# Query and key parts stored by chunk, and a head's load split into queries and keys

**Profiler page.** How to read it: one execution, slowest core, us unless ns; L and a number is a source line. 1 busy time by engine, 2 the same in 40 slices (tenths; PEclk the granted TensorE clock), 3 DMA queues, 4 the chain that set the end, 5 groups by cost and what they waited for, 6 DMA issues and landing times.

```text
span 5127.0 us, 120060 instructions
## 1 busy us (share of the span) xinstructions
PE 4726.6 (92%) x42756; PEld 2314.2 (45%) x42756; DVE 1301.7 (25%) x2985; ACT 4596.1 (90%) x5018; POOL 42.8 (1%) x76
## 2 busy tenths in 40 slices
PE   3699999999999999999999999999999999999994
PEld 2344444444444444444444444444444444444442
DVE  6114002332114321142212421223211332001125
ACT  0699999999899998999999999999989999899991
POOL 0000000000000000000000000000000000000000
PEclk7899999999999999999999999999999999999996
DMA  3423323334332423333333342433432342332312
GB/s 104 93 51 74 68 40 73 60 94 63 61 62 66 110 40 68 61 82 82 53 66 62 74 93 38 88 59 86 72 53 60 62 111 41 61 60 43 59 29 65
DMA packets 132339, 344.89 MB, mean 67 GB/s; under 512 B 21709, under 2 KB 89752, under 8 KB 118424
## 3 DMA queue, kind: packets, MB, share of 16 engines
q1 hardware_dynamic: 131760, 336.83, 33.6%
HBM read 218.87 MB, written 117.87 MB: 66 GB/s over the span
## 4 chain that ended last, share of the span: by engine, by line
PE 66%; ACT 21%; issue 7%; DVE 3%; DMA 1%; ACTq 1%; SPq 1%; DVEq 0%
PE PO L980 31%; PE S L957 27%; ACT E L545 21%; PE PO L878 2%; PE PO L916 1%; PE PO L871 1%; PE PO L866 1%; PE PO L895 1%; PE PO L869 1%; PE PO L902 1%; DVE DX L719 0%; ACTq L543 0%; DMA QA<-shift_scratch 0%; ACTq L538 0%; DVE XN L613 0%
## 5 line engine op out<-in xcount | busy, mean ns | idle before, releaser
L545 ACT ACTIVATE E<-S 128x1008 f32<-128x1008 f32 x4992 | 4589.9, 1046 | 418.2 <-PE S L957 363.7
L980 PE MATMUL PO<-E,VX 128*32 128x393 f32 (+4 forms) x27136 | 2509.4, 486 | 28.0 <-issue 24.3
L957 PE MATMUL S<-QA,KA 50*128 50x504 f32 (+28 forms) x13120 | 1995.0, 389 | 223.8 <-ACT E L545 96.2
L957 PEld LDWEIGHTS S<-QA,KA 50*128 50x128 f32 x13120 | 1229.4, 185 | 1158.8 <-ACT E L545 822.0
L980 PEld LDWEIGHTS PO<-E,VX 128*32 128x32 f32 x27136 | 767.5, 109 | 1096.4 <-issue 510.8
L781 DVE COPY OB<-PO 128x393 f32<-128x393 f32 x128 | 72.8, 569 | 1344.6 <-PE PO L980 1344.6
L878 PE MATMUL PO<-XNT,WQK 128*128 128x224 f32 x448 | 149.4, 424 | 38.6 <-DVE QB L669 38.0
L669 DVE TENSOR_SCALAR QB<-PO,BQK 128x448 f32<-128x448 f32 (+1 forms) x112 | 76.6, 684 | 356.1 <-PE PO L878 346.0
L719 DVE RECIPROCAL DX<-DX 128x3138 f32<-128x3138 f32 x8 | 158.1, 19765 | 15.8 <-DMA DX<-o_scratch 15.8
L878 PEld LDWEIGHTS PO<-XNT,WQK 128*128 128x128 f32 x448 | 72.9, 200 | 144.9 <-issue 96.7
L630 DVE COPY H<-PO 128x512 f32<-128x512 f32 (+1 forms) x56 | 35.5, 633 | 337.8 <-PE PO L866 337.3
(11 more groups left out here) (80 smaller groups left out, 1135.5 us busy)
## 6 DMA issues: line engine op xcount, KB each, us to landing
QA<-qk_scratch SPq DMA_DIRECT2D x384, 196.1 KB
KA<-qk_scratch SPq DMA_DIRECT2D x384, 196.1 KB
o_scratch<-OB SPq DMA_DIRECT2D x128, 196.5 KB, 1.9
qk_scratch<-PARTS SPq DMA_DIRECT2D x64, 392.5 KB, 3.5
qk_scratch<-PARTS SPq DMA_DIRECT2D x64, 392.0 KB, 4.0
v_scratch<-VRES SPq DMA_DIRECT2D x32, 400.0 KB, 3.1
VH<-v_scratch SPq DMA_DIRECT2D x64, 200.0 KB, 4.1
DX<-o_scratch SPq DMA_DIRECT2D x48, 196.5 KB
```

Source lines behind the costliest of these rows:

```text
L545: nc.scalar.activation(E[:, at:at + UW].rearrange("p (n w) -> p n w", w=BW), S[u % SLOTS][:, :, 0:BW], ACT.Exp, scale=SCALE).then_inc(prob ...
L957: last = nc.tensor.matmul(S[u % SLOTS][0:r, n, at:at + w], KA[par][rows_, kt * P:kt * P + r].bitcast(F32R), QA[par][rows_, q0:q0 + w].bitc ...
L980: last = nc.tensor.matmul(PO[half][32 * j:32 * j + 32, to:to + c1 - c0], VX[par][0:r, kt, :], E[0:r, c0 % EW:c0 % EW + c1 - c0], start=kt ...
```

**Starting point.**

| What | Value |
|---|---|
| Time, median of 3 runs | 5126.05 us (5125.8 to 5131.55) |
| Time of the profiled execution | 5128.83 us |
| Span of the profiled execution | 5127.0 us |
| TensorE matmul busy | 4726.6 us (92%) |
| ScalarE busy | 4596.1 us (90%) |
| VectorE busy | 1301.7 us (25%) |
| Stretch 92 to 103 us: TensorE, VectorE busy | 0.00, 1.32 us |
| Stretch 132 to 143 us: TensorE, VectorE busy | 0.00, 0.89 us |
| Stretch 143 to 168 us: TensorE, VectorE, ScalarE busy | 0.58, 0.00, 0.04 us |
| TensorE's granted clock, mean of the span | 0.97 |

**Computes.**

```python
def tower(x, cls_tok):                                  # x: 8 x 3 x 224 x 224
    h = concat(cls_tok, cls, patches(x) @ W.T + b)      # 8 x 3138 x 128
    # attention, 8 heads of 16
    q, k, v = split(layernorm(h) @ Wqkv.T + bqkv)
    q, k = rope(q), rope(k)
    h = h + softmax(q @ k.T * 16 ** -0.5) @ v @ Wproj.T + bproj
    # one of 16 experts per image, by the mean token
    y = layernorm(h)
    s = softmax(mean(y) @ Wg + bg)
    e = argmax(s)
    return h + s[e] * (y @ We[e] + be[e])
```

**Change tried.** The spans of the stores become pairs of chunks, each stored in both parts as soon as both of its chunks are made; the counter `parts_ready` now counts chunks, and VectorE waits on it where it waited on its own chain. A head's load becomes two functions: values and queries first, then keys and shifts. For the first image the queries' load is issued between the stores of queries and the stores of keys.

```diff
--- before.py
+++ after.py
@@ -127,7 +127,7 @@
 PACE = 2
 QUARTERS = [(0, 7), (7, 13), (13, 19), (19, NT)]
 NQT = len(QUARTERS)
-QSPAN = [(x, y) for x, y in ((0, 785), (785, 1570), (1570, 2354), (2354, N))]
+QSPAN = [(0, 2), (2, 4), (4, 6), (6, NC)]
 MLOADS = 2 * 3
 KR = 3 * HD
 TOP12 = 0xfffff000
@@ -349,10 +349,11 @@
                     sp.dma_start(v_s[a, :, 2 * i:2 * i + 2, :, :], V[:, 2 * i:2 * i + 2, :, :]).then_inc(v_stored, 16)
 
             def store_parts(a, side, g=None, u=0):
-                wait_apart(sp, parts_ready, 2 * a + side + 1, passed)
-                for p in range(PARTS_):
-                    for i, (x, y) in enumerate(QSPAN):
-                        paced(g, u + PACE * (4 * p + i))
+                for i, (c0, c1) in enumerate(QSPAN):
+                    wait_apart(sp, parts_ready, 2 * NC * a + NC * side + c1, passed)
+                    x, y = CHUNKS[c0][0], CHUNKS[c1 - 1][0] + CHUNKS[c1 - 1][1]
+                    for p in range(PARTS_):
+                        paced(g, u + PACE * (2 * i + p))
                         sp.dma_start(qk_s[a, side, p, :, x:y], PARTS[:, p, x:y]).then_inc(qk_stored, 16)
 
             def rows(a, head, side, p):
@@ -376,19 +377,24 @@
                                          NHL[:, r, :]).then_inc(m_stored, 16)
                 wait_apart(sp, m_stored, 32 * HEADS * a + 32 * HEADS + 32, passed)
 
-            def load_head(a, head, par, g=None):
+            def load_queries(a, head, par, g=None):
+                comps = slice(head * HD, (head + 1) * HD)
+                sp.dma_start(VH[par][:], v_s[a, :, head, :, :]).then_inc(v_in[par], 16)
+                for n, base in enumerate((0, TILE)):
+                    for i, at in enumerate(ROWS_AT):
+                        paced(g, PACE * (3 * n + i))
+                        sp.dma_start(QA[par][base + at:base + at + HD, 0:N],
+                                     qk_s[a, 0, Q_PARTS[i], comps, :]).then_inc(qk_in[par], 16)
+
+            def load_keys(a, head, par, g=None):
                 comps = slice(head * HD, (head + 1) * HD)
                 for n, base in enumerate((0, TILE)):
                     for i, at in enumerate(ROWS_AT):
-                        to = slice(base + at, base + at + HD)
-                        paced(g, PACE * (7 * n + 2 * i))
-                        sp.dma_start(QA[par][to, 0:N], qk_s[a, 0, Q_PARTS[i], comps, :]).then_inc(qk_in[par], 16)
-                        paced(g, PACE * (7 * n + 2 * i + 1))
-                        sp.dma_start(KA[par][to, :], qk_s[a, 1, K_PARTS[i], comps, :]).then_inc(qk_in[par], 16)
-                    paced(g, PACE * (7 * n + 6))
+                        paced(g, PACE * (6 + 3 * n + i))
+                        sp.dma_start(KA[par][base + at:base + at + HD, :],
+                                     qk_s[a, 1, K_PARTS[i], comps, :]).then_inc(qk_in[par], 16)
                     sp.dma_start(QA[par][base + SHIFT_AT:base + SHIFT_AT + SHIFT_ROWS, 0:N],
                                  shift_s[HEADS * a + head, :, 0:N]).then_inc(qk_in[par], 16)
-                sp.dma_start(VH[par][:], v_s[a, :, head, :, :]).then_inc(v_in[par], 16)
 
             def store_o(g, half):
 
@@ -435,14 +441,16 @@
             load_pixels(1)
             store_v(0)
             store_parts(0, 0)
+            sp.wait_ge(qk_stored, 128)
+            sp.wait_ge(v_stored, 64)
+            sp.wait_ge(rows_set, 4)
+            load_queries(0, 0, 0)
             store_parts(0, 1)
             with sp.If(needed > 0):
                 find_maxima(0)
             sp.wait_ge(qk_stored, 256)
-            sp.wait_ge(v_stored, 64)
             sp.wait_ge(shift_zeroed, 16)
-            sp.wait_ge(rows_set, 4)
-            load_head(0, 0, 0)
+            load_keys(0, 0, 0)
             with sp.Fori(0, B) as b:
                 for h in range(HEADS):
                     g = HEADS * b + h
@@ -453,7 +461,8 @@
                     if h < HEADS - 1:
                         wait_apart(sp, scores, UPH * g + 1, passed)
                         wait_apart(sp, v_staged, g + 1, passed)
-                        load_head(b, h + 1, (h + 1) % 2, g)
+                        load_queries(b, h + 1, (h + 1) % 2, g)
+                        load_keys(b, h + 1, (h + 1) % 2, g)
                     else:
                         with sp.If(b < B - 1):
                             wait_apart(sp, scores, UPH * g + 1, passed)
@@ -461,7 +470,8 @@
 
                             sp.wait_ge(qk_stored, 256 * b + 512)
                             wait_apart(sp, v_stored, 64 * b + 128, passed)
-                            load_head(following(b), 0, 0, g)
+                            load_queries(following(b), 0, 0, g)
+                            load_keys(following(b), 0, 0, g)
                     if h == 1:
                         with sp.If(b > 0):
                             load_den(previous(b), b, g, 28)
@@ -682,10 +692,9 @@
                     ac.link(nc.vector.tensor_scalar(hi.bitcast(U32), QB[:, 0:w].bitcast(U32), TOP12, None,
                                                     ALU.bitwise_and), a)
                     last = nc.vector.tensor_tensor(lo, QB[:, 0:w], hi, ALU.subtract)
-                    if g == NG - 1:
-                        last.then_inc(parts_ready, 1)
-                    else:
-                        ac.link(last, a)
+                    last.then_inc(parts_ready, 1)
+                    if g < NG - 1:
+                        dve.wait_ge(parts_ready, 2 * NC * a + NC * side + g + 1)
 
             def maxima_job(a):
                 with dve.Fori(0, HEADS) as head:
```

**Effect.** Faster: a run takes 0.68% less time than it did.

The changed kernel took 5093.02 us (median of 4 runs, 5086.88 to 5097.06) beside 5127.29 us for the kernel before (5125.8 to 5131.55): ratio 0.9932, 95% interval 0.992 to 0.9943. That is 34.3 us less.

The account below looks back on a forecast made before the run. It took TensorE and ScalarE to fill the attention loop almost without a break, with serial work before the first head. Removing 4 us behind queries, 4 behind keys and 12.5 of load gave 5126 - 20.5 = 5105.5 us, range 5094 to 5116.

Parts of the forecast that it names:

- The sign and the main place: Stretch before the first head, where nothing overlaps: serial stores and load shortened, 20.5 us less; 0.87 faster by over 0.2%.
- The tail behind the stores: Before the first head: two of eight stores remain behind the last chunk, removing about 4 us behind queries and keys each.
- The first load: Before the first head: query pieces and values move while keys are made; about 11.5 of 24.2 us stay, 12.5 us removed.
- No difference from the new order: Attention loop: the other 63 loads are long done when needed, so their new order was expected to change nothing.
- The rival that would have made it slower: Loop: TensorE waits one 1.03 us issue at each of 63 later heads, 65 us lost, 5170 us; chance of slower 0.03.

**Why the prediction was right in direction and too small.**

**The sign and the main place, right.** The forecast read that nothing overlaps ahead of the first head, and that shortening the serial order of stores and load there is a gain at full price. The first score matmul moved from 167.42 to 141.15 us, and with the new order ahead of the first head alone the kernel took 5095.1 us beside 5124.6 us. This is the main cause: about 26 of the 34.3 us. Two steps of the forecast failed, the size of the stores' part there and the gain of nothing in the loop. The stores' missing 6.4 us and the loop's 9 us, taken one at a time off the forecast of 5105.5 us, give about 5099 and 5096.5 us, both within its range; only together do they leave it.

**The tail behind the stores, mis-sized: 4 us forecast per side, 6.9 and 7.5 us measured.** The step that failed read a store's landing of 4.04 us as a delay that each store has, and the spacing of about 1 us between issues as SyncE's own cost, so that two stores would still need some 6 us. Both were the queue. The chain of the kernel before shows the first two issues, with at most one store queued ahead of them, at 0.33 and 0.43 us, and the second of them at 93.54 us where the forecast had it at about 94.6 to 95 (start us, us, what):

```profile
93.17 0.33 SPq L356
93.54 0.43 SPq L356
```

Transfers of the kernel before, 92 to 104 us, in 40 slices:

```profile
GB/s 0 0 0 0 0 0 136 377 398 366 387 419 387 419 397 397 408 408 408 397 387 366 398 346 419 408 398 408 387 429 397 429 397 241 0 0 0 0 0 0
DMA packets 1152, 3.21 MB, mean 268 GB/s; under 512 B 128, under 2 KB 128, under 8 KB 1152
```

3.21 MB at about 400 GB/s are 8.0 of the 9.63 us that VectorE waited, and one of the eight stores, 0.40 MB, takes 1.0 us at that rate, which is the spacing of the later issues. The other 1.6 us are what the bytes leave over. Two stores of 0.23 MB would by that need 1.15 us plus 1.6 us, an estimate of 2.75 us; 2.71 and 2.70 us were measured. With the last two stores made four times as large (0.92 MB each) the tail was 5.88 us, 4.6 us of it bytes at that rate. The two tails differ by 1.38 MB and 3.18 us, which is 433 GB/s. The Trainium skill, "DMA: Bandwidth & Descriptors", section "Anatomy of one DMA — SWDGE (gpsimd) path", gives a fixed part of about 2.0 us and bytes at 436 GB/s for one transfer issued by GpSimd; for 1.84 MB, taken as one, that would be an estimate of 6.2 us. The trace's 5.88 us, for two transfers issued by SyncE, agrees in form and is a little less.

**The first load, nearly right: 12.5 us forecast, 11.0 us measured** (24.24 to 13.27 us). Six key pieces and two shifts take more than the 11.5 us that the forecast had by proportion, and the queries' load does hide behind the making of the keys, which lasts 30.4 us where it lasted 30.2 us. Some 0.7 us of the excess come from the second head: its values, now first in its load, are issued at 131.70 us, while the first head's keys still move. With the loads and stores of the loop as before and the new order ahead of the first head, the same stretch lasted 12.56 us, and with the loop's new order alone the old first load lasted 24.94 us in place of 24.24 us. The rest of the 26.27 us by which the first score moved is 1.04 us by which the query parts were ready earlier, less the 0.2 us of the keys. In three kernels whose code up to there is that of before they were ready 0.5 to 0.9 us earlier as well, so most of this is no more than the scatter of executions.

**"No difference from the new order" in the loop: wrong, 0 us forecast, 8 to 9 us measured.** The argument was that TensorE waits for a load only once, so that the order of the other 63 loads can't matter. With the new order in the loop alone the kernel took 5115.2 us beside 5124.6 us, 9 us less (by the interval 5 to 14 us). With queries and keys grouped in the loop and everything else as before it took 5109.4 us beside 5126.2 us; with the pacing shortened and the order kept, 5124.2 us, which is no difference. Moving the values to the front of the old order cost 8 us (5135.0 beside 5126.8 us). So the order of transfers counts although no engine waits for their data. For the grouping alone the place is mostly head 7 of an image (14 of the 16.8 us): there the load can be issued only after the expert's choice, some 12 us into the head, and it still drains when TensorE comes to a standstill that the profile puts down to "issue". That standstill lasted 3.0 to 3.8 us in images 2 to 7 before and 1.6 to 2.7 us with the grouping. Around its end the granted clock fell to the lower of its two levels (1.2 GHz) in all six of these heads before and in two of six with the grouping; over all ten kernels traced, such heads without that fall lasted 78.1 to 79.8 us and those with it 79.9 to 84.6 us. One packet of the instruction queue is seen 2.9 to 3.6 us before TensorE goes on, and on average it came 1.1 us sooner with the grouping. That TensorE waits there for instructions held up among the load's packets is the reading that fits; it was not isolated, and the cause of the delay stays open. The Trainium skill, "Runtime: NRT & Kernel Launch", section "Instruction fetch mechanics", says that a taken branch to a place outside the fetched window makes the engine wait for a transfer of that page. This case shows that only in part: beside the standstill there is one packet of 0.02 MB, but TensorE's last branch instruction lies 3.9 us ahead of the standstill, and no run shows which engine's page it was.

**The rival that would have made it slower** was that the new order makes each of 63 later heads wait an issue for its load. That did not happen: TensorE's waits for a load number one before and one after.

**What to carry to other kernels.**

When stores sit on the critical path, work out the bytes behind the last piece at the rate that the trace shows before reading a landing time as a fixed delay: here 4.04 us were read from the last of eight queued stores, and two smaller ones landed within 2.7 us. Send finished pieces while the next are made, and keep what remains behind the last piece small. And a transfer that nobody waits for can still cost time by when and in what order it moves, so read the rows in which the busiest engine waits for "issue" beside the transfers that run then.

**What the runs showed that was not expected.**

Reordering loads that are never waited for moved the time by 0.16% up (values first, interleaved) to 0.35% down (queries and keys grouped). A standstill of 3.27 us of TensorE cost more than itself: in one head 7 of the kernel before the granted clock was 1.00 until it, then 0.59 for the following 2.5 us, and ten matmuls that take 1.48 us at the upper level took 2.41 us. The same kernel's executions differ by up to 16 us (5117.14 to 5133.3 us for the kernel before). Among the ten kernels' traces, heads 1 to 4 and 6 repeat within 0.2 us, and heads 0, 5 and 7 differ by up to 2.5, 3.1 and 6.5 us; these three are the heads in which the granted clock falls. No kernel was traced twice, so that its own scatter lies there too is likely but not shown.
